# Experts of the first chunk between its attention steps, routing weights on GpSimd, and an order written as run lengths

**Profiler page.** How to read it: one execution, slowest core, us unless ns; L and a number is a source line. 1 busy time by engine, 2 the same in 40 slices (tenths; PEclk the granted TensorE clock), 3 DMA queues, 4 the chain that set the end, 5 groups by cost and what they waited for, 6 DMA issues and landing times. The chain is left out here.

```text
span 1677.2 us, 17433 instructions
## 1 busy us (share of the span) xinstructions
PE 1250.9 (75%) x5745; PEld 705.0 (42%) x5745; DVE 1243.1 (74%) x2032; ACT 577.6 (34%) x1269; POOL 414.6 (25%) x224
## 2 busy tenths in 40 slices
PE   5999974789867885579957796478976698675364
PEld 2774431347533432246733443234753343233142
DVE  4456759965599776994679975996559977895793
ACT  1332223235533224225433223332553322432431
POOL 3000004710054002740034200571005400251360
PEclk9559986897779997898669998789677999776656
DMA  6001211200012111110012121110001211110110
GB/s 194 3 1 47 71 40 51 75 1 1 5 63 77 47 55 47 48 51 1 1 45 66 56 60 38 55 47 1 2 7 61 82 43 49 41 61 0 47 54 7
DMA packets 49209, 71.44 MB, mean 43 GB/s; under 512 B 7744, under 2 KB 29664, under 8 KB 48992
## 3 DMA queue, kind: packets, MB, share of 16 engines
q1 hardware_dynamic: 47008, 69.28, 13.6%
q10 hardware_dynamic: 2112, 1.05, 0.2%
HBM read 69.00 MB, written 1.31 MB: 42 GB/s over the span
## 5 line engine op out<-in xcount | busy, mean ns | idle before, releaser
L1593 POOL TENSOR_TENSOR dBu<-du,b_row 128x1024 f32<-128x1024 f32 x120 | 298.3, 2486 | 216.0 <-DVE hs L1436 211.0
L980 ACT ACTIVATE pm<-dt,w_a_neg 128x512 f32<-128x512 f32 x128 | 88.5, 692 | 382.2 <-DVE hs L1432 381.9
L767 PE MATMUL pm<-bc_p,w_sel_bc 96*128 96x512 bf16 x128 | 58.4, 456 | 184.7 <-DVE hs L1445 165.1
L1436 DVE TENSOR_TENSOR_SCAN hs<-dA,state,dBu 128x512 f32<-128x512 f32 x128 | 174.7, 1365 | 0.0
L1432 DVE TENSOR_TENSOR_SCAN hs<-pm,state,dBu 128x512 f32<-128x512 f32 x128 | 163.4, 1277 | 5.6 <-POOL dBu L1593 5.3
L742 PE MATMUL pm<-w_ident,hs 128*128 128x128 f32 x1024 | 164.0, 314 | 0.0
L1445 DVE TENSOR_TENSOR hs<-hs,pm 128x1024 f32<-128x1024 f32 x128 | 156.4, 1222 | 5.8 <-PE pm L767 1.4
L742 PEld LDWEIGHTS pm<-w_ident,hs 128*128 128x128 f32 x1024 | 147.5, 164 | 23.4 <-issue 15.6
L904 ACT ACTIVATE rot<-pa 128x512 f32<-128x512 f32 x132 | 78.2, 592 | 221.0 <-PE pa L646 211.1
L1261 DVE SCALAR_TENSOR_TENSOR rot<-rot,pa 128x512 f32<-128x512 f32 x132 | 90.4, 685 | 72.6 <-ACT rot L904 72.4
L631 PE MATMUL pa<-prob,ring 128*128 128x512 f32 x256 | 131.1, 594 | 4.6 <-DVE prob L1272 4.6
(11 more groups left out here) (255 smaller groups left out, 2081.5 us busy)
## 6 DMA issues: line engine op xcount, KB each, us to landing
b_row<-b_rows SPq DMA_DIRECT2D x128, 256.0 KB, 3.2
ring<-in_experts SPq DMA_DIRECT2D x128, 192.0 KB, 2.3
tab<-in_tab SPq DMA_DIRECT2D x4, 1024.0 KB, 5.8
xin<-in_x SPq DMA_DIRECT2D x4, 256.0 KB, 2.9
w_expert_w<-in_expert_w SPq DMA_DIRECT2D x1, 1024.0 KB, 7.0
out_y<-fin ACTq DMA_DIRECT2D x4, 256.0 KB, 2.2
w_wq<-in_wq SPq DMA_DIRECT2D x1, 512.0 KB, 4.2
w_wk<-in_wk SPq DMA_DIRECT2D x1, 512.0 KB, 4.5
```

The source lines that it names most:

```text
L1436: dve.tensor_tensor_scan(hs[:, i % 3, 1, 0:N(c)], dA[:, i % 2, 1, 0:N(c)], dBu[:, i % 2, 1, 0:N(c)], state[:, l, 1, s:s + 1], ALU.mult, AL ...
L1593: pool.tensor_tensor(dBu[:, i % 2, :, 0:N(c)], du[:, :, 0:N(c)], b_row[:, i % B_RING, 0:N(c)].unsqueeze(1).to_broadcast([P, HALVES, N(c)]) ...
```

**Timings so far.**

- time, median of 3 runs: 1685.42 us (1678.89 to 1688.52)
- the profiled execution: 1679.03 us, span 1677.2 us
- TensorE matmul busy: 1250.9 us (75%)
- VectorE busy: 1243.1 us (74%)
- ScalarE busy: 577.6 us (34%)
- GpSimd busy: 414.6 us (25%)
- mean granted TensorE clock: 0.814

**Reference program.**

```python
# layer 0, attention (x normalised): 16 heads of 8, local window of 64 plus every 64th key
out = (softmax(local) @ v + softmax(global) @ vg) @ Wo
# layer 0, mixture of experts, on the same normalised x: 64 experts of inner width 64, top 6 of 4 groups
shared = silu(x @ sg_w.T) * (x @ su_w.T) @ sd_w.T
scores = sigmoid(x @ gate_w.T) + gate_bias
comb   = top-6 weights, normalised, zero elsewhere          # tokens x 64
h      = silu(einsum('th,eih->eti', x, eg_w)) * einsum('th,eih->eti', x, eu_w)
routed = einsum('eti,ehi,te->th', h, ed_w, comb)
x1 = x + attention + shared + routed
# layer 1: two Mamba blocks (di 256, 16 states, a scan over the tokens) with an MLP each,
# beside it a second mixture of 16 experts, top 6; then norms and the final sum
```

**Patch.**

- In the first chunk the router's logits are made as soon as the normalised tokens are transposed, its top-k stands in the `qk` steps, and the `moe` steps stand between the `att` steps. The experts of that chunk use `pm`, and `dBu` for the hidden values.
- The routing weights are no longer spread by a matmul. `comb` is transposed in float32, stored to DRAM, and each pair's two rows are loaded, each over 64 partitions, into a ring of 3 (`comb_row`). The multiply by them is on GpSimd. The bf16 three-way split of `comb` (`rt_split`) and `sel_moe` are gone.
- The gate product alternates between banks 0 and 2, and the down product comes two steps behind instead of one. The ring of expert weights has 6 places instead of 4.
- In chunks 1 to 3 the transpose of `comb` stands after attention step 14.
- The order is written out as run lengths (`HEAD`, `MIDDLE`, `LAST`) instead of costs.
- The early loads are ordered anew: router and shared weights, first experts, then the rest.

```diff
-PER, RING = 1, 4
+PER, RING = 1, 6
+COMB_RING = 3
+COMB_TURN = 14
-COST = { ... }
+HEAD = (
+    "14a 2r 2a 1r 6a 1r 4a 2m 1a 2m 1a 2m 1a 2m 2a 2m 3a 1m 1a 1m 1a 2m 2a 1m 1a 3m 1a 3m 1a 2m 7a 4m 1d "
+    "2a 4m 1a 2m"
+)
+MIDDLE = (
+    "10t 1s 3t 2s 3t 1s 1t 1s 2t 5s 1t 1s 1t 2s 2t 1s 1t 1s 2t 1s 1t 1s 1t 1s 5t 2s 1t 1s 2t 1s 2t 3s 1t "
...
+LAST = (
+    "9t 4s 4t 3s 2t 1s 3t 1s 2t 1s 2t 1s 1t 1s 1t 6s 1t 5s 1t 1s 1t 1s 1t 1s 1t 1s 1t 12s 2t 50s"
+)
...
         def first_chunk():
-            steps = start0(0)
-            out = steps[:3]
-            for n, step in enumerate(steps[3:]):
-                out += [step] + [(name, 0, k, 0) for name, k in seen[n:n + 1]]
-            return out + layer0(0) + [("decay", 0, 0, 0)]
+            begin = start0(0)
+            out = begin[:3]
+            for n, step in enumerate(begin[3:]):
+                out += [step] + [(name, 0, k) for name, k in seen[n:n + 1]] + ([("rt_logit", 0, 0)] if n == 5 else [])
+            out += [("rt_turn", 0, 0), ("rt_T", 0, 0)] + row(0, "att", ATT * T(0) + 3) + steps(0, "o_turn o_T o_out")
+            return merge(HEAD, a=out, r=row(0, "rt_top", 4), m=row(0, "moe", M), d=[("decay", 0, 0)])
+        def banks(c):
+            return pa if c else pm
+        def hid(c, n):
+            return prob[:, n % 2, 0:N(c)] if c else dBu[:, 0, n % 2, 0:N(c)]
+        def gate_bank(n):
+            return 2 if n % 2 else 0
...
 # SyncE
+            def comb_load(c, pair):
+                if pair >= COMB_RING:
+                    sp.wait_ge(moe_h.sem, moe_h.at(c, pair - COMB_RING + 1))
+                for e in range(2):
+                    sp.dma_start(comb_row[e * INTER:(e + 1) * INTER, pair % COMB_RING, 0:N(c)],
+                                 t["comb_rows"][c, 2 * pair + e, 0:N(c)].partition_broadcast(INTER)).then_inc(comb_in[pair % COMB_RING].sem, 16)
...
 # TensorE, moe(c, n)
-                pe.wait_ge(moe_s.sem, moe_s.at(c, n))
-                pe.matmul(pa[:, 0, 0:N(c)], expert(pair, 0), xT, start=True, stop=True).then_inc(moe_g.sem, 1)
-                pe.wait_ge(moe_up.sem, moe_up.at(c, n))
-                pe.matmul(pa[:, 1, 0:N(c)], expert(pair, 1), xT, start=True, stop=True)
-                pe.matmul(pa[:, 2, 0:N(c)], sel_moe[:, i * P:(i + 1) * P], combT[:, h, 0:N(c)], start=True, stop=True).then_inc(moe_u.sem, 1)
-                moe_down(c, n - 1)
+                pe.wait_ge(moe_s.sem, moe_s.at(c, n - 1))
+                pe.matmul(banks(c)[:, gate_bank(n), 0:N(c)], expert(pair, 0), xT, start=True, stop=True).then_inc(moe_g.sem, 1)
+                pe.wait_ge(moe_up.sem, moe_up.at(c, n))
+                pe.matmul(banks(c)[:, 1, 0:N(c)], expert(pair, 1), xT, start=True, stop=True).then_inc(moe_u.sem, 1)
+                if n >= 2:
+                    moe_down(c, n - 2)
...
 # VectorE, moe(c, n)
                 dve.tensor_tensor(up[:, n % 2, 0:N(c)], up[:, n % 2, 0:N(c)], banks(c)[:, 1, 0:N(c)], ALU.mult).then_inc(moe_up.sem, 1)
-                dve.wait_ge(moe_up.sem, moe_up.at(c, n + 1))
-                dve.tensor_tensor(hid[:, n % 2, 0:N(c)], up[:, n % 2, 0:N(c)], pa[:, 2, 0:N(c)], ALU.mult).then_inc(moe_h.sem, 1)
...
 # GpSimd
+            def moe(c, n):
+                if n == 0:
+                    return
+                settle()
+                arrived = comb_in[(n - 1) % COMB_RING]
+                pool.wait_ge(arrived.sem, arrived.at(c, 32 * ((n - 1) // COMB_RING + 1)))
+                pool.wait_ge(moe_up.sem, moe_up.at(c, n + 1))
+                pool.wait_ge(moe_d.sem, moe_d.at(c, n - 1))
+                alone(moe_h, c, n, pool.tensor_tensor(
+                    hid(c, n), up[:, n % 2, 0:N(c)], comb_row[:, (n - 1) % COMB_RING, 0:N(c)], ALU.mult))
```

More of the change, by code:

```diff
@@ L145, in build @@
         sd_w = weight("sd_w", [P, P])
+        n_mid = len(loads) - n_early
+        wo = weight("wo", [P, P])
         router_w = weight("router_w", [P, E1])
@@ L207, in build @@
         e_rcp = sb("e_rcp", [P, TILES])
-        comb_p = sb("comb_p", [P, TILES, 2, P // HALF_E, HALF_E], BF16)
-        combT = sb("combT", [P, 2, CHUNK], BF16)
-        gate_act, up, hid = rot[:, 0], rot[:, 1], prob
+        combT = sb("combT", [E0, CHUNK])
+        comb_row = sb("comb_row", [P, COMB_RING, CHUNK])
+        gate_act, up = rot[:, 0], rot[:, 1]
         resT = oT
@@ L265, in build @@
         pm = ctx.enter_context(nc.psum_tensor("pm", [P, 4, CHUNK], F32))
-        early, late, init = once("early"), once("late"), once("init")
+        early, mid, late, init = once("early"), once("mid"), once("late"), once("init")
         pro_v, pro_a, pro_p, pro_g = (once("pro_" + e) for e in "vapg")
         x_in, tab_in, y_out = signal("x_in", 16), signal("tab_in", 16), signal("y_out", 16)
-        w_in = [signal(f"w_in{r}", 16 * LOADS // RING) for r in range(RING)]
+        w_in = [signal(f"w_in{r}", 16 * len(range(r, LOADS, RING))) for r in range(RING)]
         ln_v, ln_rs = signal("ln_v", 4, 6), signal("ln_rs", 2)
@@ L279, in build @@
         oT_ps, oT_ok, wo_ps = signal("oT_ps"), signal("oT_ok"), signal("wo_ps")
-        rt_ps, rt_sig, rt_v = signal("rt_ps", 2), signal("rt_sig"), signal("rt_v", 19, 4)
-        rt_ok = signal("rt_ok")
+        rt_ps, rt_sig, rt_v = signal("rt_ps", 2), signal("rt_sig"), signal("rt_v", 15, 4)
+        rt_ok, comb_stored = signal("rt_ok"), signal("comb_stored", 16)
+        comb_in = [signal(f"comb_in{r}", 32 * len(range(r, PAIRS, COMB_RING))) for r in range(COMB_RING)]
         M = PAIRS + 1
@@ L313, in build, with steps @@
         e_dram = t["experts"].rearrange("(n q) p w f -> p n q w f", q=PER)
-        def steps(c, names, k=0, scale=1.0):
-            return [(name, c, k, scale * COST[name] * N(c) / CHUNK) for name in names.split()]
+        def steps(c, names, k=0):
+            return [(name, c, k) for name in names.split()]
         def row(c, name, count):
-            return [(name, c, n, COST[name] * N(c) / CHUNK) for n in range(count)]
+            return [(name, c, n) for n in range(count)]
         norm = "ln_var ln_std ln_norm ln_turn ln_T"
@@ L348, in layer0, with merge @@
                     out.append(tops.pop(0))
-            return out + tops + steps(c, "o_turn moe o_T o_out rt_turn rt_T") + row(c, "moe", M)[1:]
+            return out + tops + steps(c, "o_turn moe o_T o_out") + row(c, "moe", M)[1:]
         def states(c):
[L352 to L366, removed]
+            out = steps(c, start_m, 0) + row(c, "scan", DS + 1) + steps(c, end_m, 0) + steps(c, "m_turn m_T " + start_m, 1)
+            return out + [(name, c, DS + 1 + n) for name, c, n in row(c, "scan", DS + 1)] + steps(c, end_m, 1) + steps(c, rms + " final", LAYERS)
+        def merge(order, **streams):
+            out, taken = [], {name: 0 for name in streams}
+            for run in order.split():
+                name, count = run[-1], int(run[:-1])
+                out += streams[name][taken[name]:taken[name] + count]
+                taken[name] += count
+            assert all(taken[name] == len(streams[name]) for name in streams)
+            return out
         def merged(c):
@@ L370, in merged, with logit_bank @@
             beside = now[:2] + following[:4] + now[2:4] + following[4:6] + now[4:6] + following[6:7] + now[6:] + following[7:]
-            tokens = end0(c) + beside + ffn_steps(c) + layer0(c + 1)
-            return merge(tokens, length(end0(c)), states(c))
+            return merge(MIDDLE, t=end0(c) + beside + ffn_steps(c) + layer0(c + 1), s=states(c))
         def last_chunk(c):
-            return merge(end0(c) + router(c) + ffn_steps(c), length(end0(c)), states(c), 1)
+            return merge(LAST, t=end0(c) + router(c) + ffn_steps(c), s=states(c))
         seen = [(name, 0) for name in ("g_stat", "g_std", "g_norm", "g_turn", "g_T", "g_kv", "g_rot")]
         def first_chunk():
-            steps = start0(0)
-            out = steps[:3]
-            for n, step in enumerate(steps[3:]):
-                out += [step] + [(name, 0, k, 0) for name, k in seen[n:n + 1]]
-            return out + layer0(0) + [("decay", 0, 0, 0)]
+            begin = start0(0)
[4 more added lines that the diff above has]
+            return merge(HEAD, a=out, r=row(0, "rt_top", 4), m=row(0, "moe", M), d=[("decay", 0, 0)])
         def qk_bank(c, p):
             return 2 if c else 2 * (p % 2)
+        def banks(c):
+            return pa if c else pm
+        def hid(c, n):
+            return prob[:, n % 2, 0:N(c)] if c else dBu[:, 0, n % 2, 0:N(c)]
+        def logit_bank(c):
+            return pa[:, 2, :] if c else pm[:, 0, :]
+        def gate_bank(n):
+            return 2 if n % 2 else 0
         def run_chunks(engine):
@@ L393, in go @@
                     engine[name](c, k)
-            for name, c, k, _ in first_chunk():
+            for name, c, k in first_chunk():
                 go(name, c, k)
             for chunk in range(CHUNKS - 1):
-                for _, name, c, k in merged(chunk):
```

(91 more changed lines are left out.)

64 lines of the change are left out of this document (20 added, 44 removed), and 3 rows, old and new, of the table MIDDLE.

**After the run.** Faster: a run takes 4.5% less time than it did.

The changed kernel takes 1609.05 us (median of 4, 1605.66 to 1614.11) beside 1685.91 us for the kernel before: a ratio of 0.9553, with a 95% interval of 0.9514 to 0.9591. The profiled execution has a span of 1607.2 us, 70.0 us less than before.

What follows compares the result with a forecast made beforehand. One engine at a time was taken to set the first chunk's pace, neither VectorE nor TensorE alone the later chunks'. From 1685 us, 35 for the first chunk and 27 for the later three came off: 1623 us, range 1575 to 1668.

Steps and rivals of the forecast that it cites:

- the two terms that were priced: First chunk mixing attention with experts, 35 us, and lighter expert steps in the three later chunks, 27 us: 62 us gained.
- the new order I count as nothing: Whole kernel: the new order of steps was given no gain in the sum.
- 27 forecast for the lighter steps: Three later chunks: multiply off VectorE (22 us) and pick matmul off TensorE (12 us) give 9 us each, 27 in all.
- 35 forecast: First chunk: experts between attention steps hold the clock near 0.9; 35 of 41 us taken, the rest left for waits.
- 136 us were forecast for attention and experts: First chunk: attention about 53 us plus experts 83 us make 136 us where they took 177.
- the way to a slower end: GpSimd's in-order multiply waits and delays dBu for scans: 125 us, ending near 1748 us; chance of slower 0.08.

**Why the time came out near the forecast, and by which steps.**

**The main cause.** Of the 70.0 us between the two profiles the largest part is the new order, in which layer 0 of one chunk runs beside the Mamba part of another: 24.0 us in the three merged chunks when it was put alone into the kernel before (1658.1 us instead of 1682.7 for the whole kernel), and 4.6 in the tail. Next comes the first chunk, 22.0 us, most of it from mixing attention and experts: with the attention ahead of the experts again, and all else kept, the kernel took 1624.2 us instead of 1609.1. The lighter expert steps (no pick matmul, the weight multiply on GpSimd, two gate banks) brought the last 19.4 us. The whole came out near its forecast partly by luck: the two terms that were priced, 62 us together, brought 41.4, and the order, put at nothing, brought 28.6.

**The step that failed: "the new order I count as nothing".** The three merged chunks in the four kernels that have either order and either kind of expert step:

| | order by the cost table | new order |
|---|---|---|
| old expert steps | 1192.0 us | 1168.0 us |
| new expert steps | 1196.4 us | 1148.6 us |

At first sight the lighter steps bring nothing in the old order, and the order brings 47.8 us with them. But the two kernels in the left column do not have one order: the table, applied to a list with three steps fewer, puts 26 of the 89 Mamba steps one step elsewhere. In the right column the shared steps stand in exactly the same order. A merged chunk cut at its first and last expert step shows where the times differ (mean of the three chunks, us):

| | ahead of the experts | the experts | after them |
|---|---|---|---|
| before | 246.4 | 142.9 | 8.1 |
| before, new order | 237.0 | 144.6 | 7.8 |
| changed, order by the cost table | 254.1 | 135.1 | 9.6 |
| changed | 240.5 | 133.6 | 8.7 |

The lighter steps shorten the stretch of the experts under either order, by 7.8 and by 11.0 us. The new order shortens the stretch ahead of them, by 9.4 us in the kernel before. In the changed kernel the table's order loses 7.7 us there against the kernel before, though no step in that stretch became heavier; the shifted steps are the likely reason, but that is not shown. So the 62 us that the changed kernel lost with the table's order (1671.4 us) are more than the new order brought: 4.5 of them in its profile are the unchanged first chunk, 5.9 are a tail that ran in the same order as in the kernel before.

In the first merged chunk no engine was full (TensorE 292 of 380 us, VectorE 290). Against the table's order the changed kernel had 10.3 us less idle time on TensorE there, and 7.7 us less busy time for the same matmuls, at a clock of 0.84 instead of 0.81.

**The merged chunks: 27 forecast for the lighter steps, 19.4 measured; with the order 43.4.** The argument was 22 us off VectorE and 12 us off TensorE for each chunk, of which 9 would show. Both prices were too high. The pick matmul was priced by the 379 ns of its record, but the next matmul starts 0.21 us after it:

```profile
180.69 0.38 PE L655 MATMUL pa<-combT,w_sel_moe 128*128 128x512 bf16 x1
180.90 0.59 PE L631 MATMUL pa<-prob,ring 128*128 128x512 f32 x1
```

After the scans, where TensorE sets the pace, the expert steps came closer by 0.22 us (2.57 apart instead of 2.79), which is 7 us for 32 steps and not 12. Beside scans, where VectorE was busy nearly all the time (50.5 of 51.5 us), they came closer by 0.52 us (5.20 instead of 5.72) and not by the 0.69 us of the multiply, since VectorE's scan with two SBUF inputs took 1.47 instead of 1.26 us beside GpSimd's multiply. The multiply alone, put back on VectorE with the order kept, cost 13.7 us in the three chunks. Of the 11.0 us that the experts' stretch gave in each chunk, 3.5 were lost again ahead of it (237.0 to 240.5 us); why is open.

**The first chunk: 35 forecast, 22.0 measured.** The mechanism was right. Attention alone ran at a granted clock of 0.54 with TensorE always busy, that is mostly at the lower level, 1.2 GHz; mixed with the experts it runs at 0.89, and single attention steps between experts cost 2.6 us, as forecast. With attention set ahead of the experts again the clock fell to 0.55 and 18.4 us came back, of which up to 4.5 can be scatter, since the unchanged first chunk took 207.6 us in one kernel and 212.1 in another. The size was off: 136 us were forecast for attention and experts, and from the first expert on alone they take 155. Runs of two to seven attention steps, in which the clock falls to about 0.7, are not the reason. An even mixture held the clock at 0.98 and cut TensorE's busy time from 149.8 to 140.7 us, and the first chunk still took 206.0 us instead of 207.6, since TensorE then waited for the softmax chain, 7.4 us of it for VectorE's copy of the transposed probabilities. The forecast priced the steps by TensorE alone.

The Trainium skill, TensorE: Matmul & The Clock Gate, in Part 1: The HAM clock gate, says that "the default state is throttled, and activity releases the throttle". The first chunk agrees for the dense expert matmuls (1.00). For attention it does not: TensorE was recorded busy 80.5 of 83.5 us, with matmuls of 32x64 and 128x8 among them, and the clock was 0.55.

**GpSimd's order, the way to a slower end: it did not come.** A multiply on GpSimd that waits for its operand was feared to delay `dBu`, which each scan needs, and priced at 125 us. The first scan half waits 5.3 us for `dBu` in the whole run, before and after. GpSimd has 153 of 400 us to do and is mostly early; TensorE waited for its product 4.6 us in the whole run.

**The tail** was not priced, and brought 4.6 us. With the new order in the merged chunks alone it stayed at 255.5 us; with the changed kernel's own order it takes 251.0.

What stays open: which of the run lengths make the order's gain, since only the whole order was exchanged, and what made the table's order slower in the changed kernel than in the kernel before. Without the lag of two steps and the second gate bank the kernel took 1618.7 us, 9.7 more; 2.9 us in each merged chunk stand in the experts' stretch (136.5 instead of 133.6), and for the rest the intervals overlap.

**What to carry to other kernels.**

Where several engines follow one fixed list and none is full, price the order too: here it brought more in the merged chunks than the work taken off the engines. Try the two together and apart, with the order written out, because a rule that lays the order out anew for every list changes two things at once. Where a total doesn't fit, cut the trace at the same work in each kernel; the stretch that differs says which of the two it was. Price a matmul that is taken out by the distance to the next start, not by the length of its record. Small matmuls that run at a low granted clock are best placed between dense ones, as long as there is other work for TensorE while their chain through VectorE and ScalarE runs. Before mixing more finely, look at that chain's length: clock won back can turn into waiting.

**What the runs showed of the hardware.**

With the multiply on GpSimd VectorE's scan of two SBUF inputs took longer, and so did GpSimd's `dBu`. The tile view by line, of the scan half that reads `dA` and `dBu`, in the kernel with the multiply on VectorE and in the changed kernel (durations in ns: least, median, most):

```profile
L1494 DVE TENSOR_TENSOR_SCAN hs<-dA,state,dBu x128: 1257/1260/3317, 258.8 to 1593.0; 128x512 f32<-128x512 f32 x128
```

```profile
L1488 DVE TENSOR_TENSOR_SCAN hs<-dA,state,dBu x128: 1258/1348/3315, 249.2 to 1566.9; 128x512 f32<-128x512 f32 x128
```

Its mean goes from 1364 to 1448 ns, and that of GpSimd's `dBu` from 2472 to 2671 ns. The other scan half, whose decay comes from PSUM, stays at 1276 ns. In sum that is 11 us of VectorE and 24 us of GpSimd (128 x 0.084 and 120 x 0.199). The Trainium skill, GPSIMD Engine Reference, section Specifications, says that GpSimd shares its SBUF interfaces with VectorE, with contention for VectorE instructions with two SBUF inputs. These runs agree: the form with two SBUF inputs slows, the one with an input in PSUM doesn't.

The clock also differs between kernels with the same instructions: with one and the same order, the tail took 255.6 us in the kernel before and 261.5 us in the changed one with the old order. TensorE was busy 144.0 and 150.1 us in it with the same 448 matmuls, at clocks of 0.63 and 0.54 in the last 40 us. It doesn't always cost as much: in the new order TensorE was busy 142.7 us in the tail of the changed kernel and 137.5 us with its attention ahead of the experts, and the tails took 251.0 and 250.4 us.
